# A two-part graph network: split exponentials, halved GpSimd work, in-place output, setup work in the first pair

## The edit

- The setup vectors on VectorE (12 operations for the attention layers, 4 for the projection) move from before the first attention output into slots 0, 1 and 2 of the first pair; the bias and the first layer's attention row are loaded by two DMAs of their own, ahead of the other small inputs; GpSimd does the first mask additions before the weights' low parts; the weights are staged in other tiles.
- A late graph's four exponentials are split: two stay at the end of the slot before, two go between the halves of the feed-forward norm. Reciprocal and scaling are halved in the same way.
- The leaky output no longer needs ScalarE's scaled copy and GpSimd's addition: the scale carries a factor 0.8, and VectorE adds 0.25 times the result and then its positive part to the residual in place, two operations per chunk.
- GpSimd's layer input and residual shift work on halves, the shift behind the mask additions, and the low part of chunk 7 waits for VectorE's normed rows.
- `scores_row` goes ahead of `up(n, layer, 4)` where there is no late graph; the mask copies move within their slots.
- After the last slot, the last residual is shared by VectorE (two chunks) and GpSimd (two), and VectorE applies the last norm.

```diff
-        vec_rows = o_tmp[0:VECS, 0, 0:P]
-        a_row = normed[:, 0:2, :]
+        vec_rows = normed[0:VECS, 0, 0:P]
+        a_row = o_tmp
...
-        stage = [probs[:, :, :].rearrange("p c n -> p (c n)"), x_res[:, :, :, :].rearrange("p s c d -> p (s c d)")]
+        stage = [x_res[:, :, :, :].rearrange("p s c d -> p (s c d)"),
+                 mask_g[:, :, :, :].rearrange("p s c n -> p (s c n)").bitcast(F32)]
...
-                    sp.wait_ge(o_ready.sem, o_ready.at(g, c + 1))
+                    sp.wait_ge(o_leaky.sem, o_leaky.at(g, c + 1))
...
+            sp.dma_start(bias_col[:, 0, :], attn_b.rearrange("(o l) -> o l", o=1).broadcast_to([P, LAYERS])).then_inc(
+                loaded_first.sem, 16)
+            sp.dma_start(attn_row[:, 0:1, :, :], attn_w[0:1].rearrange(
+                "(o l) (t d) -> o l t d", o=1, t=2).broadcast_to([P, 1, 2, D])).then_inc(loaded_first.sem, 16)
...
-            def final_out(g, banks, chunks):
-                pe.wait_ge(wh_scaled.sem, wh_scaled.at(g))
+            def final_out(g, banks, chunks, step=None):
                 for c in chunks:
+                    if c < 2 and step is not None:
+                        pe.wait_ge(ln2_apply.sem, ln2_apply.at(step, c + 1))
                     if c >= 2:
                         pe.wait_ge(o_leaky.sem, o_leaky.at(g, c - 1))
                     for j in range(NC):
+                        if c == 0 and j % 2 == 0:
+                            pe.wait_ge(wh_scaled.sem, wh_scaled.at(g, j // 2 + 1))
                         last = pe.matmul(banks[c % 2][:, 0:D], probs[:, j, c * P:(c + 1) * P], wh[:, j, 0:D],
...
-            pe.wait_ge(setup_v.sem, setup_v.at(SETUP - 1))
...
+                if s.attend and s.late is None and (s.layer_a > 0 or s.begins):
+                    scores_row(n + 1)
...
                 if s.late is not None:
-
-                    pe.wait_ge(ln2_apply.sem, ln2_apply.at(n - 1))
-                    final_out(s.late[0], free, (0, 1))
-                if not soon:
+                    final_out(s.late[0], free, (0, 1), n - 1)
+                if s.late is not None:
                     scores_row(n + 1)
-                if s.late is not None:
                     final_out(s.late[0], free, (2, 3))
...
+                        if s.layer == LAST:
+                            pe.wait_ge(setup_v.sem, setup_v.at(SETUP - 1))
...
+            final_turn(B - 1, ps_t, None)
             pe.wait_ge(o_leaky.sem, o_leaky.at(B - 2))
-            final_turn(B - 1, acc[0], B * LAYERS)
...
-            def final_exps(g):
-                for j in range(NC):
+            def final_exps(g, chunks):
+                for j in chunks:
                     act.wait_ge(g_neg.sem, g_neg.at(g, j + 1))
                     act.activation(probs[:, j, :], probs[:, j, :], ACT.Exp, bias=col_neg[:, j:j + 1],
                                    accum_out=col_sum[:, j:j + 1]).then_inc(g_exp.sem, 1)
-
-            def output_low(g, banks):
-                for c in range(NC):
...
-                        act.wait_ge(o_ready.sem, o_ready.at(g - 1))
-                    act.activation(o_tmp[:, c % 2, :], banks[c % 2][:, 0:D], ACT.Copy, scale=SLOPE).then_inc(o_low.sem, 1)
...
+                    if s.late is not None:
+                        final_exps(s.late[0], (2, 3))
+                    if not s.begins:
                         ff_apply(n - 1, other, 1)
...
-                    if s.keep is not None:
-                        keep_mask(*s.keep)
...
+                        final_exps(s.ff_graph, range(NC))
                         continue
-                    if s.late is not None:
-                        output_low(s.late[0], free)
...
+                    if s.keep is not None:
+                        keep_mask(*s.keep)
...
-                        final_exps(s.final[0])
+                        final_exps(s.final[0], (0, 1))
...
-            output_low(B - 2, acc[0])
-            final_apply(B - 1, 1)
-            final_h(B - 1, acc[0])
+            final_h(B - 1, ps_t)
...
-            final_exps(B - 1)
-            output_low(B - 1, acc[0])
+            final_exps(B - 1, range(NC))
...
             def neighbour_max(n, side):
-                dve.wait_ge(sj_bc.sem, sj_bc.at(n))
                 dve.tensor_scalar(s_j8[:, :], s_j, 1.0 - SLOPE, None, ALU.mult)
                 dve.tensor_scalar(s_j2[:, :], s_j, SLOPE, None, ALU.mult)
+                dve.wait_ge(sj_bc.sem, sj_bc.at(n))
...
-                    final_scale(late)
+                    final_scale(late, 0)
...
+                if late is not None:
+                    final_scale(late, 1)
...
-            def final_scale(g):
-                dve.wait_ge(g_exp.sem, g_exp.at(g))
-                dve.reciprocal(col_r[:, :], col_sum[:, :]).then_inc(g_r.sem, 1)
-                dve.wait_ge(g_r.sem, g_r.at(g))
-                for c in range(NC):
-                    last = dve.tensor_scalar(wh[:, c, 0:D], wh[:, c, 0:D], col_r[:, c:c + 1], None, ALU.mult)
+            def final_scale(g, half):
+                chunks = (2 * half, 2 * half + 1)
+                cols = slice(2 * half, 2 * half + 2)
+                dve.wait_ge(g_exp.sem, g_exp.at(g, 2 * half + 2))
+                dve.reciprocal(col_r[:, cols], col_sum[:, cols]).then_inc(g_r.sem, 1)
+                dve.wait_ge(g_r.sem, g_r.at(g, half + 1))
+                for c in chunks:
+                    last = dve.tensor_scalar(wh[:, c, 0:D], wh[:, c, 0:D], col_r[:, c:c + 1], 1.0 - SLOPE, ALU.mult, ALU.mult)
                 last.then_inc(wh_scaled.sem, 1)
...
-            def final_leaky(g, banks, chunks):
+            def final_leaky(g, side, banks, chunks):
                 for c in chunks:
+                    dve.wait_ge(o_done.sem, o_done.at(g, c + 1))
+                    dve.scalar_tensor_tensor(out=x_res[:, side, c, :], in0=banks[c % 2][:, 0:D], scalar=SLOPE / (1.0 - SLOPE),
+                                             in1=x_res[:, side, c, :], op0=ALU.mult, op1=ALU.add).then_inc(o_low.sem, 1)
                     dve.wait_ge(o_low.sem, o_low.at(g, c + 1))
-                    dve.tensor_tensor(o_tmp[:, c % 2, :], banks[c % 2][:, 0:D], o_tmp[:, c % 2, :],
-                                      ALU.max).then_inc(o_leaky.sem, 1)
+                    dve.scalar_tensor_tensor(out=x_res[:, side, c, :], in0=banks[c % 2][:, 0:D], scalar=0.0,
+                                             in1=x_res[:, side, c, :], op0=ALU.max, op1=ALU.add).then_inc(o_leaky.sem, 1)
...
-            dve.wait_ge(loaded.sem, loaded.at(SMALL - 1))
+            dve.wait_ge(loaded_first.sem, loaded_first.at(0))
...
-            dve.wait_ge(w_high.sem, w_high.at(0))
-            dve.wait_ge(w_low.sem, w_low.at(0))
-            bounded_scores(0, 0)
-
-            for l in range(1, LAYERS):
+            def attention_vectors(l):
...
+            def projected_vectors():
+                for k in range(KC):
+                    for t in range(2):
+                        step(dve.tensor_tensor_reduce(junk[:, D:2 * D], w_last[:, k, 0:D], a_row[:, t, :], 1.0, 0.0,
+                                                      ALU.mult, ALU.add, w_last[:, k, D + t:D + t + 1]))
...
+            bounded_scores(0, 0)
+            dve.wait_ge(loaded.sem, loaded.at(SMALL - 1))
             dve.wait_ge(vec_ready.sem, vec_ready.at(0))
...
+                        final_mask(pair * 2 + 1, 1)
...
+                    if s.side == 1 and s.layer == LAST:
+                        final_mask(pair * 2 + 1, 1)
...
-                    if s.keep is not None:
-                        final_mask(*s.keep)
...
+                    if first and s.side == 0 and s.layer + 1 < LAYERS:
+                        attention_vectors(s.layer + 1)
+                    if first and s.side == 1 and s.layer == 0:
+                        projected_vectors()
...
+                    if s.side == 1 and s.layer == 1:
+                        final_mask(pair * 2, 0)
...
-            final_scale(B - 2)
-            final_leaky(B - 2, acc[0], range(NC))
+            final_scale(B - 2, 0)
+            final_scale(B - 2, 1)
+            final_leaky(B - 2, 0, acc[0], (0,))
+            for c in range(NC // 2):
+                dve.wait_ge(ln2_apply.sem, ln2_apply.at(B * LAYERS - 1, 1))
+                dve.tensor_tensor(normed[:, c, :], normed[:, c, :], g2_row[:, LAST, :], ALU.mult).then_inc(last_scaled.sem, 1)
+                dve.wait_ge(last_scaled.sem, last_scaled.at(0, c + 1))
+                last = dve.tensor_tensor(x_res[:, 1, c, :], x_res[:, 1, c, :], normed[:, c, :], ALU.add)
+            last.then_inc(last_ready.sem, 1)
+            final_leaky(B - 2, 0, acc[0], (1,))
+            dve.wait_ge(last_ready.sem, last_ready.at(0))
             final_norm(B - 1, 1, B * LAYERS - 1)
-            final_shift(B - 1)
+            final_leaky(B - 2, 0, acc[0], (2, 3))
+            dve.wait_ge(lng_rstd.sem, lng_rstd.at(B - 1))
+            for c in range(NC):
```

(106 more changed lines are left out.)

## What the kernel has to compute

```python
def _L0_gnn_ref(node_features, adjacency_matrix, attn_w, attn_b, W1, b1, W2, b2, g1, beta1, g2, beta2):
    ...
    for l in range(attn_w.shape[0]):
        si = x @ attn_w[l, :d]
        sj = x @ attn_w[l, d:]
        scores = si[:, :, None] + sj[:, None, :] + attn_b[l]
        scores = jnp.where(scores >= 0, scores, 0.2 * scores)
        scores = jnp.where(mask, scores, -jnp.inf)
        attn = jax.nn.softmax(scores, axis=-1)
        agg = jnp.einsum('bij,bjd->bid', attn, x)
        h = layernorm(x + agg, g1[l], beta1[l])
        ff = jax.nn.gelu(h @ W1[l] + b1[l], approximate=False) @ W2[l] + b2[l]
        x = layernorm(h + ff, g2[l], beta2[l])
    return x
def _L1_gnn_ref(h, W, a, adj):
    ...
    Wh = jnp.matmul(h, W)
    ...
    e = _leaky(s_i[:, :, None] + s_j[:, None, :])
    e = jnp.where(adj > 0, e, jnp.float32(-9000000000000000.0))
    attention = jax.nn.softmax(e, axis=1)
    h_prime = jnp.einsum('bij,bjf->bif', attention, Wh)
    return _leaky(h_prime)
h = jnp.maximum(_layernorm(x, axis=-1), 0.0)
x = x + _L0_gnn_ref(h, adj, ...)
h = jnp.maximum(_layernorm(x, axis=-1), 0.0)
x = x + _L1_gnn_ref(h, L1_gnn_W, L1_gnn_a, adj)
```

## The kernel as it stood

| what | value |
| --- | --- |
| time, median of 3 runs (lowest to highest) | 2198.04 us (2192.24 to 2198.4) |
| the profiled execution's own time | 2196.82 us |
| its span | 2195.0 us |
| TensorE matmul busy (PE) | 1917.9 us, 87% |
| VectorE busy (DVE) | 1612.7 us, 73% |
| ScalarE busy (ACT) | 1245.4 us, 57% |
| GpSimd busy (POOL) | 917.4 us, 42% |
| PE busy in the first 30 us, and from 30 to 60 us | 5.75 us, 15.48 us |
| PE busy from 1500 to 2000 us | 449.35 us |
| PE busy in the last 35 us | 17.79 us |

### Its profile

The page is one execution under the profiler, slowest core; times in us unless marked ns, Lnnn a source line. Parts: engine busy times, 40 slices in busy tenths (PEclk is TensorE's granted clock), DMA queues, the critical chain, the costliest instruction groups (busy, mean ns, idle before and its releaser), DMA issues. The chain is left out here.

```text
span 2195.0 us, 30851 instructions
## 1 busy us (share of the span) xinstructions
PE 1917.9 (87%) x11009; PEld 1630.5 (74%) x11009; DVE 1612.7 (73%) x4893; ACT 1245.4 (57%) x1988; POOL 917.4 (42%) x657
## 2 busy tenths in 40 slices
PE   3888888998899988989899898899989998898995
PEld 2677777787777777778778787777777777777873
DVE  6666786778866787777976789677886678776653
ACT  2555555656565555564665655655556555656552
POOL 2344444444433453435434343444443345343542
PEclk9898999999999999999999999999999999999997
DMA  4000100011000110001100011000100011000100
GB/s 153 20 29 20 57 12 6 15 35 34 11 20 1 39 34 6 20 1 40 39 1 20 6 39 34 1 20 20 49 11 20 1 39 30 10 10 1 30 1 20
DMA packets 40481, 52.33 MB, mean 24 GB/s; under 512 B 2910, under 2 KB 30856, under 8 KB 40328
## 3 DMA queue, kind: packets, MB, share of 16 engines
q1 hardware_dynamic: 40328, 50.37, 7.2%
HBM read 41.97 MB, written 8.39 MB: 23 GB/s over the span
## 5 line engine op out<-in xcount | busy, mean ns | idle before, releaser
L482 PE MATMUL acc<-w_hi,gelu_hi 128*128 128x256 f32 x1536 | 480.3, 313 | 2.4 <-DVE gelu_lo L960 2.4
L1241 POOL TENSOR_TENSOR gelu_lo<-g_full,gelu_hi 128x512 fp32r<-128x512 f32 x240 | 311.5, 1304 | 319.9 <-ACT gelu_hi L698 307.1
L482 PE MATMUL acc<-w_hi,gelu_lo 128*128 128x256 f32 x1536 | 442.0, 288 | 0.0
L482 PE MATMUL acc<-w_lo,gelu_hi 128*128 128x256 f32 x1536 | 441.3, 287 | 0.0
L690 ACT ACTIVATE g_full<-ps_u,vec_all 128x512 f32<-128x512 f32 x384 | 259.2, 688 | 314.4 <-PE ps_u L455 188.2
L416 PE MATMUL acc<-x_nat,probs 128*128 128x257 f32 x1536 | 375.2, 394 | 46.3 <-DVE normed L923 24.5
L1210 POOL TENSOR_TENSOR columns<-columns 128x4 f32<-128x4 f32 x128 | 135.9, 1061 | 598.0 <-DVE columns L842 598.0
L416 PEld LDWEIGHTS acc<-x_nat,probs 128*128 128x128 f32 x1536 | 281.6, 192 | 137.1 <-ACT probs L665 44.5
L482 PEld LDWEIGHTS acc<-w_hi,gelu_hi 128*128 128x128 f32 x1536 | 301.7, 196 | 7.5 <-DVE gelu_lo L960 3.3
L482 PEld LDWEIGHTS acc<-w_lo,gelu_hi 128*128 128x128 f32 x1536 | 302.0, 197 | 4.3
L482 PEld LDWEIGHTS acc<-w_hi,gelu_lo 128*128 128x128 f32 x1536 | 299.7, 195 | 0.0
(11 more groups left out here) (124 smaller groups left out, 3725.8 us busy)
## 6 DMA issues: line engine op xcount, KB each, us to landing
adj_in<-adj_dram SPq DMA_DIRECT2D x64, 256.0 KB, 2.7
x_nat<-x_dram SPq DMA_DIRECT2D x16, 512.0 KB, 5.3
x_res<-x_dram SPq DMA_DIRECT2D x16, 512.0 KB, 4.3
out_dram<-x_res SPq DMA_DIRECT2D x64, 128.0 KB, 1.7
x_res<-L_gnn_W_dram SPq DMA_DIRECT2D x5, 1024.0 KB, 5.3
probs<-L_gnn_W_dram SPq DMA_DIRECT2D x1, 1024.0 KB, 9.7
attn_row<-L_gnn_attn_w_dram SPq DMA_DIRECT2D x1, 768.0 KB
g_row<-L_gnn_g_dram SPq DMA_DIRECT2D x1, 384.0 KB
```

The source lines that it names most:

```text
L482: last = pe.matmul(acc[side][c // 2][:, cols:cols + D], h[:, r, tok], w[:, layer, f, :], start=False, stop=(f == FC - 1 and i == 2), skip_ ...
L1241: pool.tensor_tensor(gelu_lo[:, f % RING, :], g_full[:, f % 2, :], gelu_hi[:, f % RING, :].bitcast(F32), ALU.subtract).then_inc(lo_done[0] ...
```

## On the chip

Change in run time: -3.1%.

| what | before | after |
| --- | --- | --- |
| time, median | 2198.04 us | 2126.99 us (2126.3 to 2128.42, 4 runs) |
| ratio to before, 95% interval | 1 | 0.9687 [0.9673, 0.9702] |
| span of the profiled execution | 2195.0 us | 2124.5 us |
| mean granted TensorE clock, share of full speed | 0.961 | 0.969 |
| TensorE idle (span less its busy time) | 277.1 us | 216.8 us |

The kernel is 71 us faster, about twice the forecast 36 us. TensorE's work is the same, 11009 matmuls; of the 70.5 us between the two spans, 60.3 us are idle time.

The account below looks back on a forecast made before the run. The prediction took TensorE, busy for 87% of the span, to bound the kernel, with 277 us of idle time to win. Its terms, 9 - 1.5 + 10 + 14 + 5 = 36.5 us off, gave 2162 us, range 2138 to 2187 us.

Parts of the forecast that it names:

- Direction and chance: Whole kernel: faster by over 0.3% with chance 0.87, within 0.3% 0.07, slower by over 0.3% 0.06.
- Start: Before the first attention output: setup vectors moved to later slots, 9 us off, less 1.5 us returning in the first pair.
- its first term: Before the first attention output: VectorE's setup moved later and GpSimd's weight residues behind its mask additions, 9 us off.
- The 1.5 us: First pair: about 7 us of VectorE setup work return, mostly beside TensorE, and cost 1.5 us.
- Bound rows: TensorE's 20 waits for the bounds: earlier broadcast of the scores starts VectorE's chain earlier, 0.5 us each, 10 us.
- Final attention: Late slots: moving two of four exponentials frees 1.6 us; after added costs, 1 us gained per slot, 14 in all.
- End: Serial tail with the 9.4 us wait: halved residual work on two engines and an output without ScalarE or GpSimd, 5 us.

## Afterwards

### Why the prediction was half right

A pair of graphs is worked in six slots, 0 to 5; a slot is the feed-forward part of one graph beside the attention of the other. The last attention of a graph of the pair before, a late graph, has its output in slots 1 and 3.

The main cause of the 71 us is that TensorE waits less for the last attention of the late graphs. Slots 1 and 3 became 37.6 us shorter between the two traces, 34.8 us of it in the 14 slots with a late graph. With all four exponentials put back ahead of the GELU the kernel took 2158.5 us in place of 2127.0, and with the late outputs put back on three engines 2144.9 us. The two parts lean on each other: the split exponentials alone, on the kernel before, gave only 10 us (2185.4 against 2195.6 us on that chip). TensorE then waited 13.1 us for the three-engine output, and slots 2 and 4 grew by 14.0 us; why they grew stays open.

- **Direction and chance (faster, 0.87): right.** The size was not: 36.5 us forecast with a range down to 2138 us, 71 us measured.
- **Start: right in direction, its first term too large.** The prediction took 9 us off for moving VectorE's setup behind the first attention output, less 1.5 us for its return in the first pair. The first slot begins 5.8 us earlier. The step that failed was to count all 11.8 us of the setup as work: 4.73 us were one operation, which took 0.48 us a few operations on and stood beside a weight residue of GpSimd until that ended:

```profile
32.65 4.96 POOL L1268 TENSOR_TENSOR w_lo<-x_res,w_hi 128x2048 fp32r<-128x2048 f32 x1
33.16 4.73 DVE L1111 CUSTOM_DVE_ANT_0 junk<-attn_row,beta_row,vec_all 128x256 bf16<-128x256 f32 x1
...
40.24 0.48 DVE L1111 CUSTOM_DVE_ANT_0 junk<-attn_row,beta_row,vec_all 128x256 bf16<-128x256 f32 x1
```

  This standing did not go with the setup: the residues, now behind GpSimd's mask additions, hold up VectorE's next operations, 4.48 us for an addition of 6 elements and 3.75 us for a mask operation of 0.41 us, and TensorE still waits 3.31 us behind the second. The 1.5 us can't be read by itself: the first pair's slots became 8.9 us shorter, with the other parts of the change in them. All this is read from the traces; no run undid the start alone.
- **Bound rows, 10 us from an earlier broadcast of the scores: wrong in sign.** The step that failed was to count the earlier place as an earlier start of VectorE's chain. The scores were not there: TensorE waited 34.7 us for them, and the waits for scores and bounds together rose by 5.4 us. With the broadcast back in its old place the kernel took 2115.7 us, 11 us less; with whole GpSimd operations the place made 0.7 us. Slots 2 and 4 became 12.0 us longer; the broadcast put back gave 6.9 us of this, and making GpSimd's layer input whole 47.8 us, so the halves are the larger part of it. The count was off too: 0.5 us was taken for each of 20 waits, 50.8 us, but only 12 of them, 26.7 us, lie in slots where the broadcast moved; the others are one before the first slot and seven in slots 5.
- **Final attention, 1 us per late slot, 14 us in all: the mechanism was right, the term mis-sized.** Undoing the split costs 31.5 us, 2.2 us per late slot. The wait freed was forecast well: 1.6 us, and TensorE's wait went from 2.96 to 1.33 us, 23 us over the 14 slots. Three things were weighed wrongly. The clock was left out: TensorE ran 47.8 us of these slots at 1.2 GHz before, 20.5 us after, and 54.6 us with all four exponentials put back; from slots of the kernel after with the same wait (44.8 us where the clock fell, 43.7 to 43.8 us where it did not) some 10 us of the 31.5 can be put down to the clock, an estimate. The second pair of table loads, 2.56 us, stood where TensorE had other work. And the output in place was priced as a cost, two VectorE operations for one, where putting the late outputs back on three engines cost 17.9 us.
- **End, 5 us: right in direction.** The last slot and all behind it went from 87.8 to 77.8 us. The longest wait, for the scaled values, fell from 9.4 to 7.5 us, and the split of exponentials and scaling alone, on the kernel before, brought the same 7.5 us, with 1.8 us off this stretch; with the residual shift put back whole it was 2.5 us longer than after. The rest is read from the traces alone, and it holds the last pair's share of the other gains.
- **Not in the prediction: slots 5, 25.9 us shorter in the first seven pairs.** The prediction put no term on GpSimd's residual shift and the mask copies in these slots. Timeline of such a slot before:

```profile
1334.38 2.40 POOL L1224 TENSOR_TENSOR normed<-normed,g_row 128x1024 f32<-128x1024 f32 x1 [0.53 <-ACT normed L671]
1334.42 2.37 DVE L886 TENSOR_TENSOR columns<-s_both,columns 128x4 f32<-128x4 f32 x1
...
1339.16 2.36 POOL L1233 TENSOR_TENSOR x_res<-x_res,beta_row 128x1024 f32<-128x1024 f32 x1
1339.21 3.24 DVE L1037 SCALAR_TENSOR_TENSOR mask_g<-ident_b,diag_mask,mask_t 128x128 bf16<-128x128 bf16 x4
```

and after:

```profile
1290.18 1.13 DVE L1039 SCALAR_TENSOR_TENSOR mask_g<-ident_b,diag_mask,mask_t 128x128 bf16<-128x128 bf16 x4
...
1295.03 1.28 POOL L1246 TENSOR_TENSOR normed<-normed,g_row 128x512 f32<-128x512 f32 x1
1295.22 1.12 DVE L888 SCALAR_TENSOR_TENSOR columns<-columns 128x4 f32<-128x4 f32 x1
```

  VectorE's tiny operations stood still beside GpSimd's whole ones; the halves hold them up half as long here, and the mask update no longer stands beside the residual shift. With the shift alone put back, these seven slots lost 12.8 us, and with the masks alone put back 8.5 us; but the other slots gave most of it back, so that the kernel as a whole took only 2131.4 and 2133.0 us. The split exponentials alone, on the kernel before, also took 8.1 us off these slots, and why stays open, so the shares are not settled.
- **Also not in it: halving GpSimd's layer input costs 33 us.** The prediction put no term on it. The same operation made whole, with nothing else changed, gave 2094.1 us, the fastest kernel of this study. The halves start 8.1 us into slot 2, the whole operation 9.4 us, and so the halves fall on VectorE's score operations in slots 2 and 4, which then take 1.18 us each in place of 0.17 us.

The parts do not add up: undone one by one they cost 31.5, 17.9, 6, 4 and 2 us and give back 33 and 11 us. TensorE's waits follow one another in each slot, and in several runs what one part freed showed up at another wait, with the clock's level changing along. The start and most of the tail were not undone by a run.

### What to carry to other kernels

When the bottleneck engine waits, ask what comes next behind that wait: here two parts that gave 10 us (the first alone) and 18 us (the last undone) belong together, and the price of a wait can include matmuls at the lower clock behind it; count in how many of its places the clock falls before you believe one of them. Before splitting an operation of an engine that shares a path with another, look at what the other does in the stretch where the halves now start: an earlier start can cost more than the shorter block saves. And put a broadcast earlier in an in-order program only if its input is ready there.

### What was not expected of the hardware

VectorE operations of 4 to 8 elements that read and write on-chip rows (0.16 to 0.17 us alone) took as long as a GpSimd operation on the large tiles (512 elements or more per partition) still had to run: 1.18 us beside halves, 2.37 us beside whole operations, 4.48 us beside a weight residue. The profile counts this as VectorE's busy time, not as a wait, so that part of its 77% is standing still. Beside the same GpSimd operations VectorE's passes with a PSUM operand kept their 0.68 us, and its statistics of 256 elements, with one SBUF row to read, their 0.43 us. The Trainium skill, "SBUF — State Buffer", SBUF: two separate sides, tells of a port pair that VectorE and GpSimd share as an exclusive lock, where the later one fully blocks; the rows agree (an addition with two SBUF inputs ended at 1164.42 us, 0.02 us after the GpSimd operation that began before it).

The clock did not follow the length of one wait: in the kernel after, the same wait of 1.3 us went with a fall to 1.2 GHz in 6 of 14 late slots and without one in 8. The mean granted clock moved with the order of the waits, but does not rank the kernels: 0.961 before, 0.969 after, 0.976 with the whole layer input (2094.1 us), and also 0.976 with the residual shift put back (2131.4 us).
